# The residual's product taken in the second edge pass, and the last pair without its empty tile

## Chip, cores and metric

The kernel runs on one core of a Trainium2 chip. The metric is device microseconds for one launch, the median of the executions timed.

## Reference

The reference is two layers of a graph network over N = 6250 nodes of 256 floats and 206250 edges. Only the second layer is touched. With `xn` the normalised nodes, it computes

```
# graph branch
scores = sum(q[dst] * k[src]) * scale + edge weight term
out    = segment_softmax(scores) applied to v[src], summed by dst
x_g    = layer_norm(xn + out + (xn @ ws + bs), g1, b1)      # xn @ ws: the product moved
x_g    = layer_norm(x_g + gelu(x_g @ w_ff1) @ w_ff2, g2, b2)
# mixing branch: qkv = rmsnorm(xn) @ w_qkv, softmax over features and over nodes, w_out, rmsnorm
x      = x + x_g + x_mix
# experts: 8 of them, each two relu layers and an output product, mixed by a softmax
x      = x + sum_e p_e * (relu(relu(ln(x) @ W1_e) @ W2_e) @ Wo_e + bo_e)
```

The first layer has, among others, a feed-forward of 1024 hidden units with gelu, whose last pair of tiles is touched as well.

## The kernel before

Everything is float32. Nodes lie in 50 tiles of 128 rows; 6250 rows fill 48 of them, 106 rows of the 49th, and none of the 50th. Most stages work on pairs of tiles (`NG = 25`), so the last pair has one part-filled and one empty tile. Edges, sorted by destination, lie in `C = 1632` chunks of 127. All engines run programs written out by hand, with semaphores between them; nothing is scheduled by a planner, so the order in the source is the order on each engine. The stages, in order of time:

1. First layer's node stage, first edge pass (about 328 to 2376 us of the span).
2. The first layer's feed-forward (`P3`): per pair, TensorE makes 16 products of 256 columns for the hidden units (`hidden`, L1403), ScalarE puts gelu on them (L1860), and TensorE multiplies back tile by tile (`forward`, L1414). Then a selection and the norm of the second layer (`P4`).
3. The second edge pass (`C1` and `C2`, 3103 to about 5175 us). GpSimd issues one indirect DMA per chunk (L1029) that brings 128 rows of the source nodes into a ring of 48 slots; the list of rows for 8 chunks is copied by VectorE (L2197), 16 chunks ahead. In `step`, for each chunk, TensorE spreads the rows of queries over the edges (L1479), VectorE multiplies them with the gathered rows and adds up (L2534, the score), ScalarE weighs a selection matrix with the exponentials (L1892), and TensorE sums the chunk 24 chunks later (L1220), which ScalarE copies out (L1933). TensorE may be two chunks ahead of VectorE's score (`scored`), not more. Every fourth chunk TensorE turns slot numbers (L1464) and VectorE compares them (L2539), and every eighth VectorE builds selections (L2201). One loop iteration is 48 chunks; the loops run over 34 iterations, in `C1` 17.
   Beside it, once every 16 chunks, one tile of nodes is treated (`keys`): in the first half of the pass (`C1`) TensorE multiplies the tile with `w_qkv` (L1515) behind chunk 3 of 16, VectorE splits the result into keys, values and queries behind chunk 7 and finishes the softmax of the queries behind chunk 13, and SyncE brings the turned tile (L850) and stores keys and queries (L853, L860). In the second half (`C2`) the keys come back for the context sum (L1530).
4. The experts' loop (`P6`, from about 5270 us): 25 pairs, software-pipelined. In `body` TensorE runs the 8 experts of pair `g` (`wide_layer` L1678 twice, the output product L1717) and between them the graph and mixing branch of pair `g + 2`: behind expert 1 `residual_and_mix`, which adds four products into each PSUM tile: two with `w_s` (L1608), two with `w_v` (L1610), and the mixing product (L1612). VectorE then adds the bias row `bs` (L2711). ScalarE puts relu on each layer's output, one instruction of 256 columns for each half (L2003), and VectorE mixes the expert's output in (L2808).

A float32 product shows as two records on TensorE, each with its weight load.

Of the kernel before, what the change touches and what calls it, by code (L numbers as in the profile page):

```python
# [21 lines left out]
P = 128  # L22
# [132 lines left out]
def build(nc, a, out):  # L155
    ctx = ExitStack()
    with ctx:
# [20 lines left out]
        t_kv, t_q = table("t_kv", 2 * HID), table("t_q", HID)  # L178

# [143 lines left out]
        mem_exp = flat_nb[0:MEM, 4880:4880 + P]  # L323
        side_var = flat_nb[:, 6496:6512]
# [45 lines left out]
        def col(name, i=0, n=1):  # L370
# [18 lines left out]
        q_st = [sem(f"q_st{j}") for j in range(TRIO)]  # L389
        zeroed = sem("zeroed")  # L390
# [12 lines left out]
                 "ff_ps", "ff_sb", "q_max", "q_exp", "var2_ok", "rstd2_ok", "rstd3_ok"]  # L403
# [29 lines left out]
                "C1": ["mm_b", "ev_b", "hs_ok", "q_max", "q_exp", "res_ok"],  # L433
# [93 lines left out]
        def _(sp):  # L527
# [312 lines left out]
            def keys(it, h, end=False):  # L840

                u, j = TRIO * it + h // 2, h // 2
                if h % 2 == 1:
# [10 lines left out]
                else:  # L854
                    t = u - 2
# [4 lines left out]
                    sp.dma_start(t_q[tile_rows(t), :], turn_q[(j + 2) % TRIO]).then_inc(q_st[(j + 2) % TRIO], 16)  # L860

            def keys_end(it, h):
                keys(it, h, True)
# [12 lines left out]
            def contexts_begin(it, h):  # L876
                if h == 0:
                    keys(it, h)
# [27 lines left out]
            for j in range(TRIO):  # L906
                sp.wait_ge(q_st[j], 16 * (NA if j > 0 else NA - 1))
            carry_rows(2)
# [3 lines left out]
            def load(g):  # L912
                for s in range(2):
# [6 lines left out]
                    sp.dma_start(nbuf(s, 1024, D), t_xn2T[tile_rows(t), :]).then_inc(ld[s], 16)  # L920
# [249 lines left out]
        def _(pe):  # L1170
# [226 lines left out]
            def hidden(g):  # L1397
                need(pe, "P3", "tT_sb", 2 * g + 2)
                for b in range(4):
                    wait(pe, h_sb, g * 4 + b - 3)  # L1400
                    for m in (2 * b, 2 * b + 1):
                        for k in range(KD):
                            last = mm(psB[b // 2][:, (b % 2) * 512 + (m % 2) * P2:(b % 2) * 512 + (m % 2 + 1) * P2],  # L1403
                                      s_w1[:, k, m * P:(m + 1) * P], v_T[:, k, :],
                                      start=(k == 0), stop=(k == KD - 1))
# [101 lines left out]
            def keys(it, cc):  # L1507

                u, j = TRIO * it + cc // 16, cc // 16
                if cc % 16 != 3 or isinstance(u, int) and u < 1:  # L1510
# [1406 lines left out]
```

## Time and profile before

| | us |
|---|---|
| median of 3 runs | 6760.32 |
| lowest and highest | 6754.8, 6762.92 |
| the profiled execution | 6759.98 |
| its span, first to last instruction | 6757.3 |

| stretch, us | length | TensorE busy | VectorE | ScalarE | GpSimd | clock |
|---|---|---|---|---|---|---|
| second half of `C1`, 3620 to 4134 | 514.0 | 468.3 | 386.3 | 277.6 | 383.0 | 1.00 |
| first half of `C2`, 4134 to 4650 | 516.0 | 473.0 | 346.8 | 290.7 | 390.4 | 1.00 |
| inside `P6`, 5720 to 6200 | 480.0 | 474.1 | 221.5 | 200.6 | 83.9 | 1.00 |

Clock is the granted TensorE clock as a share of full speed. A busy engine is not by itself the one that bounds a stage; what each engine waited for says more, and for TensorE the distance from one record's start to the next says more than its length.

### The profile page before, as it was taken

To read this page: it belongs to the slowest core of one execution; us is meant where nothing else is said; L and a number is where in the kernel's file an instruction comes from. 1 tells how busy PE (TensorE), PEld (TensorE's weight loads), DVE (VectorE), ACT (ScalarE), POOL (GpSimd) and SP (SyncE) were. 2 spreads that over 40 slices of the span, in tenths; PEclk is the share of its full clock that TensorE was granted. 3 is DMA by queue.
4 is the path that set the end of the run, shared out by engine and by line. 5 is a ranking of instruction groups with operands and counts; after the bars stand their busy time and mean duration, and the time that the engine had idled before them with its cause. 6 is when DMAs were issued, how large, how long until landed. Compare 5 with 4: busy or idle time off the path is not lost. (4 is left out here: it accounts for less than half of the span.)

```text
span 6757.3 us, 108892 instructions
## 1 busy us (share of the span) xinstructions
PE 5323.5 (79%) x22641; PEld 4070.1 (60%) x22641; DVE 3188.9 (47%) x10797; ACT 2693.6 (40%) x7088; POOL 3672.7 (54%) x4192
## 2 busy tenths in 40 slices
PE   3476767656666669756999999998986699999999
PEld 2244444434444458634777777666665588888888
DVE  8822222211111134545777777666665344444443
ACT  3333333332223222102555555555554244444443
POOL 2377777777777723235777777777774111111110
PEclk6588888888888879858999999999998899999999
DMA  6444444455555533254555555555554211111110
GB/s 141 142 124 125 125 125 124 125 134 138 137 138 137 135 91 106 84 170 139 148 148 147 146 146 146 139 138 139 139 139 84 90 31 30 30 29 30 30 30 6
DMA packets 489465, 744.78 MB, mean 110 GB/s; under 512 B 117334, under 2 KB 372046, under 8 KB 488105
## 3 DMA queue, kind: packets, MB, share of 16 engines
q0 software_dynamic: 171232, 467.42, 25.8%
q1 hardware_dynamic: 317770, 273.29, 16.5%
q14 instruction: 429, 3.51, 0.2%
q8 instruction: 34, 0.56, 0.0%
HBM read 593.23 MB, written 147.19 MB: 110 GB/s over the span
## 5 line engine op out<-in xcount | busy, mean ns | idle before, releaser
L1220 PE MATMUL psB<-reg 128*128 128x257 f32 x4896 | 1544.6, 409 | 363.0 <-DMA reg<-t_hs,sidx 305.2
L1029 POOL DMA_INDIRECT reg<-t_xn,sidx x1632 | 1547.3, 948 | 515.2 <-issue 469.7
L1029 POOL DMA_INDIRECT reg<-t_hs,sidx x1632 | 1550.6, 950 | 502.9 <-issue 477.9
L1220 PEld LDWEIGHTS psB<-reg 128*128 128x128 f32 x4896 | 893.6, 199 | 658.3 <-issue 315.9
L1479 PE MATMUL psA<-reg,fold 128*128 128x257 f32 x3264 | 1008.5, 390 | 137.5 <-DVE nb L2534 129.0
L2201 DVE TENSOR_TENSOR reg<-psT,slot_c 128x1024 f32<-128x1024 f32 x204 | 249.8, 1225 | 1584.4 <-PE psB L1220 1584.0
L2534 DVE SCALAR_TENSOR_TENSOR nb<-psA,reg 128x257 f32<-128x257 f32 x1632 | 665.6, 421 | 498.1 <-DMA reg<-t_xn,sidx 274.8
L1933 ACT COPY reg<-psB 128x257 f32<-128x257 f32 x1630 | 605.6, 372 | 737.3 <-PE psB L1220 714.6
L1220 PE MATMUL psA<-reg 128*128 128x257 f32 x1632 | 556.9, 458 | 401.4 <-DMA reg<-t_hs,sidx 385.2
L1479 PEld LDWEIGHTS psA<-reg,fold 128*128 128x128 f32 x3264 | 592.9, 190 | 327.4 <-DVE nb L2534 224.2
L990 POOL TENSOR_TENSOR nb<-nb,half 128x1 f32<-128x1 f32 x300 | 163.9, 564 | 1061.8 <-DVE nb L2066 1040.6
L1678 PE MATMUL psB<-reg 128*128 128x256 f32 x3200 | 732.0, 380 | 2.2 <-ACT reg L2003 2.2
L1220 PEld LDWEIGHTS psA<-reg 128*128 128x128 f32 x1632 | 339.7, 221 | 576.8 <-issue 405.9
L1892 ACT ACTIVATE reg<-reg,wcol 128x128 f32<-128x128 f32 x1632 | 658.4, 404 | 10.9
L1678 PEld LDWEIGHTS psB<-reg 128*128 128x128 f32 x3200 | 604.0, 190 | 85.6 <-ACT reg L2003 3.0
L2003 ACT ACTIVATE reg<-psB,moe 128x256 f32<-128x256 f32 x800 | 407.9, 560 | 615.0 <-PE psB L1678 615.0
L1835 ACT COPY reg<-psB 128x257 f32<-128x257 f32 x816 | 306.0, 375 | 726.2 <-PE psB L1220 707.0
L1835 ACT COPY reg<-psA 128x257 f32<-128x257 f32 x816 | 304.2, 378 | 635.9 <-PE psA L1220 616.2
L2808 DVE SCALAR_TENSOR_TENSOR reg<-psA,nb,reg 128x256 f32<-128x256 f32 x350 | 166.9, 482 | 647.0 <-PE psA L1717 647.0
L1717 PE MATMUL psA<-reg 128*128 128x256 f32 x1600 | 380.9, 381 | 1.8 <-ACT reg L2003 1.8
L1717 PEld LDWEIGHTS psA<-reg 128*128 128x128 f32 x1600 | 298.0, 190 | 48.7 <-issue 8.3
L2539 DVE TENSOR_SCALAR fold<-psT,piota 128x512 f32<-128x512 f32 x407 | 303.6, 746 | 18.6 <-issue 18.6
(440 smaller groups left out, 6689.2 us busy)
## 6 DMA issues: line engine op xcount, KB each, us to landing
t_sum<-reg SPq DMA_DIRECT2D x408, 128.5 KB
reg<-t_qk SPq DMA_DIRECT2D x1632, 16.1 KB
reg<-t_hs,sidx POOLq DMA_INDIRECT x1632
reg<-t_xn,sidx POOLq DMA_INDIRECT x1632
nb<-in_x SPq DMA_DIRECT2D x100, 128.0 KB, 2.2
nb<-t_xnT SPq DMA_DIRECT2D x100, 128.0 KB
nb<-t_xn2T SPq DMA_DIRECT2D x100, 128.0 KB, 3.7
t_sum<-zrow SPq DMA_DIRECT2D x5, 1285.0 KB
```

The source lines that it names most:

```text
L1029: nc.gpsimd.indirect_dma_start(out=GR[:, slot, 0:D], out_offset=None, in_=table_[:, :], in_offset=bass.IndirectOffsetOnAxis(ap=sidx[:, h, ...
L1220: return mm(psums[:, 0:D1], SEL[:, s, :], GR[:, ring_slot, :], start=True, stop=True)
L1479: mm(psA[cc % 2][:, 0:D1], SELT[:, cc % 8, :], ZQ[:, s, :], start=True, stop=True).then_inc(q_ps, 1)
L1678: last = mm(ps[:, m * P2:(m + 1) * P2], weights[:, e, k, m * P:(m + 1) * P], x[:, k, :], start=(k == 0), stop=(k == KD - 1))
L1717: last = mm(psA[s][:, 0:D], h2_T[:, k, s * P:(s + 1) * P], s_wo[:, e, k, :], start=(k == 0), stop=(k == KD - 1))
L1835: cp(ZS[:, cc % B, :], psZ[cc % 4][:, 0:D1]).then_inc(sum_sb, 1)
L1892: fn(SEL[:, at % B, :], SEL[:, at % B, :], ACT.Copy, scale=wcol[:, (at // B) % 3, at % B:at % B + 1]).then_inc(selw_ok, 1)
L1933: cp(ZS[:, at % B, :], psS[at % 2][:, 0:D1]).then_inc(sum_sb, 1)
L2003: last = fn(to[:, m, :], ps[:, m * P2:(m + 1) * P2], ACT.Relu, bias=moe[:, i + 1, j:j + 1], scale=moe[:, i, j:j + 1])
L2201: tt(SEL[:, (h % 2) * 8:(h % 2) * 8 + 8, :], numbers.unsqueeze(1).to_broadcast([P, 8, P]), slot_c[:, bass.ds(c8, 8)].unsqueeze(2).to_broad ...
L2534: stt(flat_nb[:, 7880 + (cc % 2) * D1:7880 + (cc % 2) * D1 + D1], psA[cc % 2][:, 0:D1], 1.0, GR[:, cc, :], ALU.mult, ALU.mult, accum_out=s ...
L2539: ts(SELT[:, (m % 2) * 4:(m % 2) * 4 + 4, :].rearrange("p a b -> p (a b)"), psT[0][:, :], piota[:, :], None, ALU.is_equal).then_inc(selt_o ...
```

## The change

The product of the tile with `w_s` moves from `residual_and_mix` into `keys` of the second edge pass, behind chunk 11 of 16. VectorE adds `bs` there, behind chunk 14, and SyncE stores the result to a new table `t_self`. In the experts' loop `t_self` is loaded in place of the turned tile, and VectorE adds it in place of `bs`. The turned tile in the pass is now brought later, after both products have read it. The last product of that stretch (the turned maximum of the keys) and the instructions behind it move by some chunks. In the last pair the layers leave out the empty tile: half the columns, or one tile of two.

```diff
         t_kv, t_q = table("t_kv", 2 * HID), table("t_q", HID)
+        t_self = table("t_self", D)
...
+        turn_self = [flat_nb[:, 5008 + j * D:5008 + (j + 1) * D] for j in range(TRIO)]
...
@@ SyncE, second edge pass, keys(it, h)
-                    if not end:
-                        need(sp, "C1", "mm_b", t + 1)
-                        sp.nop(nofuse=True)
-                        sp.dma_start(turn_xT[j], t_xn2T[tile_rows(t + TRIO), :]).then_inc(xT_in[j], 16)
                     need(sp, "C1", "ev_b", t + 1)
                     sp.nop(nofuse=True)
                     sp.dma_start(t_kv[tile_rows(t), :], turn_kv[j]).then_inc(r1_st[j], 16)
                 else:
-                    t = u - 2
+                    t, j = u - 2, (j + 2) % TRIO
...
-                    sp.dma_start(t_q[tile_rows(t), :], turn_q[(j + 2) % TRIO]).then_inc(q_st[(j + 2) % TRIO], 16)
+                    sp.dma_start(t_q[tile_rows(t), :], turn_q[j]).then_inc(q_st[j], 16)
+                    need(sp, "C1", "self_ok", t + 1)
+                    sp.nop(nofuse=True)
+                    sp.dma_start(t_self[tile_rows(t), :], turn_self[j]).then_inc(self_st[j], 16)
+                    if not end:
+                        sp.dma_start(turn_xT[j], t_xn2T[tile_rows(t + TRIO), :]).then_inc(xT_in[j], 16)
...
@@ SyncE, experts' loop, load(g)
-                    sp.dma_start(nbuf(s, 1024, D), t_xn2T[tile_rows(t), :]).then_inc(ld[s], 16)
+                    sp.dma_start(nbuf(s, 1024, D), t_self[tile_rows(t), :]).then_inc(ld[s], 16)
...
@@ TensorE, first feed-forward
-            def hidden(g):
+            def hidden(g, n=P2):
...
-                hidden(g)
-                forward(g, 0)
+                hidden(g, P if last else P2)
+                done = forward(g, 0)
                 if not last:
                     flip_tokens(g + 1)
-                forward(g, 1).then_inc(sg["mm_b"], 2)
+                    done = forward(g, 1)
+                done.then_inc(sg["mm_b"], 2)
...
@@ TensorE, second edge pass, keys(it, cc)
-                pe.wait_ge(xT_in[j], xT_base[j] + 16 * it + (0 if j == 0 else 16))
-                need(pe, "C1", "q_max", u - 1)
...
+                if cc % 16 == 3:
+                    pe.wait_ge(xT_in[j], xT_base[j] + 16 * it + (0 if j == 0 else 16))
+                    need(pe, "C1", "self_ok", u - 1)
...
+                if cc % 16 == 11:
+                    need(pe, "C1", "q_max", u)
+                    for k in range(KD):
+                        last = mm(psT[1][:, 0:D], turn_xT[j][:, k * P:(k + 1) * P], w_s[:, k, :],
+                                  start=(k == 0), stop=(k == KD - 1))
+                    last.then_inc(sg["self_ps"], 1)
...
@@ TensorE, experts' loop
+            def tiles_of(p):
+                return 1 if isinstance(p, int) and p == NG - 1 else 2
...
-                for s in range(2):
-                    for k in range(KD):
-                        mm(psRM[s][:, 0:D], nbuf(s, 1024 + k * P, P), w_s[:, k, :], start=(k == 0), stop=False)
+                for s in range(tiles_of(p)):
                     for k in range(KD):
                         mm(psRM[s][:, 0:D], nbuf(s, 1280 + k * P, P), w_v[:, k, :],
-                           start=False, stop=(k == KD - 1))
+                           start=(k == 0), stop=(k == KD - 1))
...
-            def wide_layer(ps, weights, e, x, done):
+            def wide_layer(g, ps, weights, e, x, done):
+                n = P * tiles_of(g)
...  (also ff_first, ff_second and the experts' output product by tiles_of)
@@ ScalarE: gelu of the first feed-forward and relu of the experts on 128 columns in the last pair
...
@@ VectorE, second edge pass, keys(it, cc)
+                if cc % 16 == 14:
+                    need(v, "C1", "self_ps", t + 1)
+                    wait(v, self_st[j], 16 * (it if j > 0 else it - 1))
+                    tt(turn_self[j], psT[1][:, 0:D], row("bs"), ALU.add).then_inc(sg["self_ok"], 1)
...
@@ VectorE, experts' loop, residual(p)
-                    near(tt(r[s], psRM[s][:, 0:D], row("bs"), ALU.add))
+                    near(tt(r[s], psRM[s][:, 0:D], nbuf(s, 1024, D), ALU.add))
```

How the order moves. TensorE, the loop of `C1`, chunks 11 to 13 of the last 16 of an iteration; `reg` holds selections and gathered rows, `fold` the queries' selections. Before:

```order
L1479 MATMUL psA<-reg,fold 128x257
L1504 REGISTER_ALU
L1220 MATMUL psB<-reg 128x257
L1474 REGISTER_ALU
L1478 REGISTER_ALU
L1479 MATMUL psA<-reg,fold 128x257
L1484 REGISTER_ALU
L1464 MATMUL psT<-ident,slotb 128x128 x4
```

and now, the same chunks:

```order
L1486 MATMUL psA<-reg,fold 128x257
L1511 REGISTER_ALU
L1226 MATMUL psB<-reg 128x257
L1529 MATMUL psT<-w_s,nb 128x256 x2
L1481 REGISTER_ALU
L1485 REGISTER_ALU
L1486 MATMUL psA<-reg,fold 128x257
L1491 REGISTER_ALU
```

Two products of 256 columns stand between the sum behind chunk 11 and the query product of chunk 12. TensorE in the loop of the experts, behind expert 1, where `psT` and `psB` are the two tiles' results. Before:

```order
L1678 MATMUL psB<-reg 128x256 x8
L465 REGISTER_ALU
L1608 MATMUL psT<-w_s,nb 128x256 x2
L1610 MATMUL psT<-w_v,nb 128x256 x2
L1612 MATMUL psT<-w_m,nb 128x256
L1608 MATMUL psB<-w_s,nb 128x256 x2
L1610 MATMUL psB<-w_v,nb 128x256 x2
L1612 MATMUL psB<-w_m,nb 128x256
```

and now:

```order
L1695 MATMUL psB<-reg 128x256 x8
L469 REGISTER_ALU
L1625 MATMUL psT<-w_v,nb 128x256 x2
L1627 MATMUL psT<-w_m,nb 128x256
L1625 MATMUL psB<-w_v,nb 128x256 x2
L1627 MATMUL psB<-w_m,nb 128x256
```

Four products per pair are gone from here. On VectorE the loop of `C1` ends, with the new addition:

```order
L2552 SCALAR_TENSOR_TENSOR nb,scol<-psA,reg 128x257
L2622 TENSOR_TENSOR nb<-psT,rows 128x256
L2552 SCALAR_TENSOR_TENSOR nb,scol<-psA,reg 128x257
L2564 REGISTER_ALU
L2564 TENSOR_TENSOR scb<-scol,ewb 128x16
L133 REGISTER_ALU
L133 COMPARE_AND_BRANCH
```

where L2622, between the scores of chunks 14 and 15, is new and the rest stood there before.

## Rows read from the trace of the kernel before

**Rows 1.** Busy time by stretch: length, then busy us (instructions) of each engine.

```profile
3620.00:4134.00 514.00, 468.27 (x2226) 363.84 (x2225) 386.28 (x1439) 277.64 (x859) 383.01 (x405) 1.00 0.57 146
5720.00:6200.00 480.00, 474.07 (x2273) 410.90 (x2271) 221.54 (x765) 200.56 (x424) 83.89 (x129) 1.00 0.10 30
```

**Rows 2.** The same view for the gathers of L1029 alone.

```profile
3102.80:4153.70 1050.90, 789.57 (x832) 0.99 0.57 146
3780.00:4133.00 353.00, 262.30 (x277) 1.00 0.57 146
4254.00:5101.00 847.00, 640.64 (x677) 1.00 0.57 139
```

**Rows 3.** Waits, 3617 to 4134: who waited for whom, us in total, times, longest.

```profile
POOL reg L1029 <- DVE sidx L2197: 15.3, 28, 1.1
```

**Rows 4.** Waits for gathered rows: 3100 to 3617, then 4134 to 4650.

```profile
DVE nb L2534 <- DMA reg<-t_xn,sidx: 17.6, 15, 2.1
DVE nb L2534 <- DMA reg<-t_xn,sidx: 116.4, 93, 3.2
```

**Rows 5.** Timeline of VectorE: scores of chunks 480, 496, 512; a list's copy.

```profile
3724.78 0.43 DVE L2534 SCALAR_TENSOR_TENSOR nb<-psA,reg 128x257 f32<-128x257 f32 x1
3743.78 0.43 DVE L2534 SCALAR_TENSOR_TENSOR nb<-psA,reg 128x257 f32<-128x257 f32 x1
3763.37 0.43 DVE L2534 SCALAR_TENSOR_TENSOR nb<-psA,reg 128x257 f32<-128x257 f32 x1
...
3786.07 0.17 DVE L2197 COPY sidx<-src_c 128x8 int32 x1 [3.19 <-issue]
```

**Rows 6.** Timeline of TensorE: query products of chunks 12, 13, 0 (of 16).

```profile
3758.25 0.60 PE L1479 MATMUL psA<-reg,fold 128*128 128x257 f32 x2
...
3759.55 0.60 PE L1479 MATMUL psA<-reg,fold 128*128 128x257 f32 x2
...
3762.62 0.70 PE L1479 MATMUL psA<-reg,fold 128*128 128x257 f32 x2 [0.30 <-DVE nb L2534]
```

**Rows 7.** Timeline of VectorE: the scores of chunks 13 and 14.

```profile
3760.19 0.42 DVE L2534 SCALAR_TENSOR_TENSOR nb<-psA,reg 128x257 f32<-128x257 f32 x1 [0.71 <-PE psA L1479]
...
3762.14 0.42 DVE L2534 SCALAR_TENSOR_TENSOR nb<-psA,reg 128x257 f32<-128x257 f32 x1
```

**Rows 8.** VectorE and GpSimd at chunk 816: a list's copy and a gather.

```profile
4149.48 0.35 DVE L2197 COPY sidx<-src_c 128x8 int32<-128x8 int32 x1
4153.90 0.95 POOL L1029 DMA_INDIRECT reg<-t_xn,sidx  x1 [0.30 <-issue]
```

**Rows 9.** Timeline of TensorE in the experts' loop, one iteration.

```profile
6038.95 1.03 PE L1608 MATMUL psT<-w_s,nb 128*128 128x256 f32 x4
6039.81 1.03 PE L1610 MATMUL psT<-w_v,nb 128*128 128x256 f32 x4
```

**Rows 10.** Timeline of the last pair, its begin and its end.

```profile
6707.36 1.97 PE L1678 MATMUL psB<-reg 128*128 128x256 f32 x8
...
6751.29 1.99 PE L1717 MATMUL psA<-reg 128*128 128x256 f32 x8 [1.11 <-ACT reg L2003]
...
6753.01 0.30 SPq L930 DMA_DIRECT2D out<-reg  x1
```

**Rows 11.** Timeline of the first feed-forward's last pair.

```profile
2804.70 7.07 PE L1403 MATMUL psB<-reg 128*128 128x256 f32 x32
...
2811.61 7.07 PE L1414 MATMUL psT<-reg 128*128 128x256 f32 x32
```

**Rows 12.** Groups by form: line, busy us, mean ns of one.

```profile
L2003 ACT ACTIVATE reg<-psB,moe 128x256 f32<-128x256 f32 x800 | 407.9, 560 | 615.0 <-PE psB L1678 615.0
L1966 ACT COPY nb<-psT 128x128 f32<-128x128 f32 x50 | 11.5, 299 | 0.0
L1964 ACT COPY nb<-psB 128x256 f32<-128x256 f32 x50 | 16.1, 380 | 4.8 <-PE psT L1176 4.8
L2711 DVE TENSOR_TENSOR nb<-psB,rows 128x256 f32<-128x256 f32 x25 | 10.3, 412 | 0.0
```

More of the change, by code:

```diff
@@ L389, in build @@
         q_st = [sem(f"q_st{j}") for j in range(TRIO)]
+        self_st = [sem(f"self_st{j}") for j in range(TRIO)]
         zeroed = sem("zeroed")
@@ L402, in build @@
                  "sq_red", "rstd_kv", "v_ok", "dots_ps", "dots_ok", "sum_ok", "res_ok", "tT_ps", "tT_sb",
-                 "ff_ps", "ff_sb", "q_max", "q_exp", "var2_ok", "rstd2_ok", "rstd3_ok"]
+                 "ff_ps", "ff_sb", "q_max", "q_exp", "var2_ok", "rstd2_ok", "rstd3_ok",
+                 "self_ps", "self_ok"]
         sg = {n: sem(n) for n in names}
@@ L432, in build @@
                 "P4": ["xT_ps", "xT_sb", "var_ok", "rstd_ok", "xn_ok", "mm_a", "ev_a", "sum_ok"],
-                "C1": ["mm_b", "ev_b", "hs_ok", "q_max", "q_exp", "res_ok"],
+                "C1": ["mm_b", "ev_b", "hs_ok", "q_max", "q_exp", "res_ok", "self_ps", "self_ok"],
                 "C2": ["q_max", "q_exp", "mm_a"],
@@ L1509, in keys @@
                 u, j = TRIO * it + cc // 16, cc // 16
-                if cc % 16 != 3 or isinstance(u, int) and u < 1:
+                if isinstance(u, int) and u < 1:
                     return
-                pe.wait_ge(xT_in[j], xT_base[j] + 16 * it + (0 if j == 0 else 16))
-                need(pe, "C1", "q_max", u - 1)
-                for k in range(KD):
-                    last = mm(psT[1][:, 0:3 * HID], turn_xT[j][:, k * P:(k + 1) * P], w_qkv[:, k, :],
-                              start=(k == 0), stop=(k == KD - 1))
-                last.then_inc(sg["mm_b"], 1)
+                if cc % 16 == 3:
+                    pe.wait_ge(xT_in[j], xT_base[j] + 16 * it + (0 if j == 0 else 16))
+                    need(pe, "C1", "self_ok", u - 1)
+                    for k in range(KD):
+                        last = mm(psT[1][:, 0:3 * HID], turn_xT[j][:, k * P:(k + 1) * P], w_qkv[:, k, :],
+                                  start=(k == 0), stop=(k == KD - 1))
+                    last.then_inc(sg["mm_b"], 1)
+                if cc % 16 == 11:
+                    need(pe, "C1", "q_max", u)
+                    for k in range(KD):
+                        last = mm(psT[1][:, 0:D], turn_xT[j][:, k * P:(k + 1) * P], w_s[:, k, :],
+                                  start=(k == 0), stop=(k == KD - 1))
+                    last.then_inc(sg["self_ps"], 1)
             def keys_end(it, cc):
                 keys(it, cc)
-                if cc == 43:
+                if cc == 47:
                     need(pe, "C1", "hs_ok", NT)
-                    need(pe, "C1", "q_max", NT)
+                    need(pe, "C1", "self_ok", NT)
                     tr(psT[1][:, 0:P], kmax[:, :], ident[:, :]).then_inc(pe_one, 1)
@@ L1639, in ff_second @@
                     pe.wait_ge(bo_ok, 2 * p - 2)
-                for s in range(2):
+                for s in range(tiles_of(p)):
                     for m in range(K1):
@@ L1713, in body @@
                         pe.wait_ge(l2_sb, n + 1)
-                        for s in range(2):
+                        for s in range(tiles_of(g)):
                             wait(pe, lo_ok, n * 2 + s - 1)
@@ L1911, in tops_end @@
                 tops(it, cc)
[L1912 removed]
+                if cc == 31:
                     act.wait_ge(dve_one, 9)
@@ L2000, in rectified @@
                 act.wait_ge(ready, g * EX + e + 1)
+                n = P if isinstance(g, int) and g == NG - 1 else P2
                 for m in range(KD):
                     j = e * KD + m
-                    last = fn(to[:, m, :], ps[:, m * P2:(m + 1) * P2], ACT.Relu,
+                    last = fn(to[:, m, 0:n], ps[:, m * P2:m * P2 + n], ACT.Relu,
                               bias=moe[:, i + 1, j:j + 1], scale=moe[:, i, j:j + 1])
@@ L2660, in _ @@
                     link(nc.vector.tensor_copy(w_m2[:, :], psT[1][:, 0:D]))
+            for j in range(TRIO):
+                v.wait_ge(self_st[j], 16 * (NA if j > 0 else NA - 1))
             v.wait_ge(flag_in, 32)
```

55 lines of the change are left out of this document (27 added, 28 removed).

## The prediction

> **What bounds the kernel now.** I read the busy time by stretch first, then who waited for whom, then the timeline, since the change takes work from one stage and puts it into another.
>
> In the experts' loop TensorE is busy 474.07 of 480.00 us at full clock, and the next engine less than half [rows 1]. TensorE's records follow each other without a gap: the four records of the product with `w_s` take 6039.81 - 6038.95 = 0.86 us until the next begins, 0.2155 us each [rows 9]. Whatever leaves this loop is time gained, as long as what waits for it comes from later in the same iteration.
>
> The second edge pass looks as if GpSimd bounded it. Where it is free, 677 gathers take 847.00 us, 1.251 us each, so 16 chunks take 20.02 us [rows 2]. In `C2` VectorE waits 116.4 us for gathered rows in 516 us [rows 4], the mark of a stage that is fed too slowly. In the second half of `C1` it is different. The gathers come at 353.00 / 277 = 1.274 us [rows 2], GpSimd waits 15.3 us for VectorE's lists [rows 3], and the view has no wait of VectorE for gathered rows; all of `C1` before it has 17.6 us [rows 4]. So TensorE and VectorE, tied to each other chunk by chunk, are already the bound there, by a little. The timeline says how little: 16 chunks take 3763.37 - 3743.78 = 19.59 us, or 19.00 us in the first third of an iteration (3724.78 to 3743.78); the last third, from 3763.37 to the list's copy at 3786.07, takes 22.7 us, as VectorE waits 3.19 us for nothing but its own instructions at the loop's turn [rows 5]. An iteration of 48 chunks takes 61.5 us against 60.1 us of gathers. The straight stretch has 0.43 us to spare per 16 chunks, and the turn overdraws it.
>
> **The change part by part.** My sum goes against the profiled execution, 6759.98 us; the median of the runs is 0.3 us above it.
>
> *The product added to the pass.* Four records of 256 columns, 0.86 us [rows 9], behind chunk 11 of every tile. Does TensorE wait there anyway? VectorE's score of chunk 13 begins at 3760.19, after 0.71 us of waiting for TensorE [rows 7], whose product began at 3759.55 and takes 0.60 [rows 6]. So VectorE is held by TensorE just behind the new product. From chunk 13 VectorE leads: its score of 14 begins at 3762.14 [rows 7], and TensorE's product of the next chunk 0 waits for it (0.30 us) and begins at 3762.62 [rows 6]. The chain thus goes TensorE 11, 12, 13, VectorE 13, 14, TensorE 0, and 0.86 us put between 11 and 12 shift all of it. Nothing covers it: 19.59 + 0.86 = 20.45 us is above the gathers' 20.02. 50 tiles make 43.1 us.
>
> *The addition on VectorE.* A sum of 256 columns out of PSUM takes 0.41 us [rows 12]. It stands behind the score of 14, which is what TensorE waits for, and VectorE waits again for TensorE a chunk later; in a straight stretch it costs nothing. At the loop's turn VectorE is itself the late one, and what stands ahead of the 3.19 us is added to them: 14 turns by 0.41, 5.7 us. Bounds: 0, and all 50 tiles, 20.6.
>
> *What the pass takes in.* The early wait for gathers is slack that is used up first. Its bounds are 0 and the 17.6 us of rows 4; most of it falls ahead of the first tiles and I take 5. At the end, the list for chunks 832 on was copied at 4149.48, while gather 832 (832 come before it) was issued at 4153.90 [rows 2, 8]: 4.4 us more. GpSimd is then behind by 43.1 + 5.7 - 5 - 4.4 = 39.4 us, and cannot make it up, since `C2` runs at its pace. The bounds give 43.1 - 17.6 - 4.4 = 21 and 43.1 + 20.6 - 4.4 = 59.
>
> *Waits and DMAs.* TensorE's new wait for `q_max` at chunk 11 is on what VectorE does behind chunk 7, four chunks back; the wait for `self_ok` at chunk 3 is on chunk 14 of the tile before. Behind both stand the next query products and the sums, but I expect neither to bind. On VectorE the wait for the sum holds the next scores; TensorE is two chunks past by then. SyncE gets one store of 128 KB per tile, and the load of the turned tile moves behind it, half a tile later. Its data is wanted 33 chunks on, some 40 us. Queued behind are the next query rows; the load and stores by SyncE at even groups are four short issues. I take 0 for this, and 0 to 5 as bounds. The added traffic is 128 KB in 20 us beside 146 GB/s [rows 1], 4% more.
>
> *The experts' loop.* 8 records fewer per pair, 1.72 us, in 25 pairs: -43.1 us. The waits that could eat it are those that start ahead of the product and end behind it. Of these, VectorE's shares for `turn_shares` are made at the start of the iteration, some ten us ahead. The chain from the mixing product over VectorE, the fetch and ScalarE to the next flips begins behind the removed work, and shifts with it. VectorE's addition keeps its form, and the load its size. Bounds: -46 (the first pairs run below full clock) and -30.
>
> *The last pair in its front part.* One tile fewer: two records of the mixing product and four with `w_v` (1.3 us), 16 records at half the columns (1.7) and 8 fewer in the second feed-forward product (1.7), in the loop that TensorE bounds: -4.7 us.
>
> *The last pair's experts.* Now 6753.01 - 6707.36 = 45.65 us to the store [rows 10], 8 experts of 24 records at 0.2155, 41.4 us, and waits. With one tile each expert has 16 records of 128 columns and 4 of 256, 2.6 us by columns. But relu then shows: a pair of 256-column instructions takes 1.02 us (0.56 and its predecessor's distance) [rows 12], and going from 256 to 128 columns takes 0.08 us off a copy (380 to 299) [rows 12], so a pair takes some 0.83. One expert becomes: first product set 0.86, 0.2 to ScalarE, 0.83 relu, then the output product 0.86, while the next expert's relu goes on beside it: about 2.85 us. 8 of them, 1.9 at the start and 1.5 for shares and biases are 26.5: -19 us. Bounds: -15 and -23.
>
> *The first feed-forward.* Of the last pair's `hidden`, 2811.61 - 2804.70 = 6.91 us [rows 11], half goes, and half of the `forward` behind it: -6.9 us. Both lie on the way to the end of the stage. ScalarE has to follow at 0.86 us per two instructions instead of 1.72, which the half width allows nearly; -5 at worst.
>
> Sum: 39.4 - 43.1 - 4.7 - 19 - 6.9 = -34.3; 6759.98 - 34.3 = 6725.7, so **6726 us**.
>
> **Rivals.**
>
> *A: GpSimd hides the product.* If the gathers bound `C1`, the pass costs nothing, and the time is 6759.98 - 73.7 = 6686. For it: GpSimd waits only 15.3 us for VectorE in 517 us. Against it: VectorE has no waits for rows in that stretch, and 0.43 us of slack cannot take 0.86. This is also where a rule of the Trainium skill points ("Perfetto Trace Analysis", section "Identifying the Most-Contended Engine"): TensorE's headroom is to be judged by the share of weight loading, not by matmul busy time. Here that share is 363.84 of 514.00 us, 71% [rows 1], so by it there would be room for the product and the time would be as in A; the chain through rows 6 and 7 is why I don't follow it. Chance 0.10.
>
> *B: the experts' loop gives back half.* TensorE arrives 1.72 us earlier and meets a chain that doesn't shift with it, for instance loads or the fetch of the next pair. 21 us of the gain stay out: 6747. Against it: nothing but TensorE is above half busy there [rows 1]. Chance 0.08.
>
> *C, slower: the turn of the loop.* VectorE pays 3.19 us at each turn [rows 5], with nothing to wait for, so it is the cost of getting its instructions. Both loops of `C1` grow. If the longer program of TensorE brought it such a stall too, in series with VectorE's, and VectorE's doubled, 13 turns by 6.4 us add 83 us: 6809. It makes the kernel slower from 48 us on, 3.7 us per turn. Against it: the growth is three additions on VectorE's side and six products on TensorE's, and TensorE shows no such wait at the turn now. Chance 0.06.
>
> **How the numbers follow.** The forecast has 0.76, with 6703 to 6745 as its own range: the pass 18 less or 20 more, the rest some 8 either way. What a measurement of this kernel can tell from no change is 0.2%, 13.5 us, so faster means under 6747. Faster: nearly all of the forecast, A and part of B, 0.84. The same: the rest of B, the forecast's upper edge and weak forms of C, 0.10. Slower: C, 0.06. A single range for 8 in 10 goes from 6700 to 6753; it leaves out most of A and C.
>
> **What would show it.** In `C1` 16 chunks should take about 20.4 us and an iteration 64.5; GpSimd should wait for lists much more than 15.3 us per 517, and VectorE for rows hardly at all. The pass should end about 39 us later after its begin, with `C2` at 1.251 us per gather as before. In the experts' loop an iteration should be 1.7 us shorter. The last pair should take some 26 us, with TensorE waiting for relu. I am wrong at the root if gathers in `C1` still come at 1.27 us (then A), if an iteration in the experts' loop shrinks by less than 1.5 us, or if the turn costs VectorE more than the 3.2 us it does.

## The result and the profile after

| | before | after |
|---|---|---|
| median, 8 runs each | 6760.64 us | 6784.47 us |
| ratio, 95% interval | | 1.0036 (1.0025 to 1.0047) |
| profiled execution's span | 6757.3 us | 6782.3 us |
| first score of the second pass | 3110.1 | 3105.1 |
| score of chunk 816, first of `C2` | 4149.6 | 4238.2 |
| last score | 5163.6 | 5248.2 |
| from there to the end | 1593.7 | 1534.1 |

The forecast was 6726 us and faster; the kernel became slower by 24 us, beyond the range's upper end of 6753. The table says where: `C1` takes 1133.1 us in place of 1039.5, 93.6 more, and everything behind the pass 59.6 less. The gains are there for the most part (59.6 us of the 73.7 forecast), and the price of the pass, 2143.0 - 2053.5 = 89.5 us, is more than twice the 39.4 forecast.

In the changed kernel the lines have moved: the score is L2552 (was L2534), the gather L1035 (L1029), the list's copy L2215 (L2197), the query product L1486 (L1479), the sum L1226 (L1220), the new product L1529, the new addition L2622. First the straight stretch, which is the part of an iteration away from its turn. On VectorE, the scores of chunks 496 and 512 with what stands ahead of the second:

```profile
3794.05 0.43 DVE L2552 SCALAR_TENSOR_TENSOR nb<-psA,reg 128x257 f32<-128x257 f32 x1
...
3814.16 0.18 DVE L2564 TENSOR_TENSOR scb<-scol,ewb 128x16 f32<-128x16 f32 x1
3814.40 0.17 DVE L2215 COPY sidx<-src_c 128x8 int32 x1
3814.51 0.43 DVE L2552 SCALAR_TENSOR_TENSOR nb<-psA,reg 128x257 f32<-128x257 f32 x1
```

That is 20.46 us for 16 chunks; 20.45 was forecast from 19.59 in [rows 5]. The third stretch of the same iteration ends at the turn of the loop, on VectorE (start, duration, instruction, idle time ahead of it and what ended it):

```profile
3834.10 0.41 DVE L2552 SCALAR_TENSOR_TENSOR nb<-psA,reg 128x257 f32<-128x257 f32 x1
3834.44 0.08 DVE L2552 DVE_READ_ACCUMULATOR nb<-psA,reg 128x1 f32 x1
3834.65 0.18 DVE L2564 TENSOR_TENSOR scb<-scol,ewb 128x16 f32<-128x16 f32 x1
3838.37 0.17 DVE L2215 COPY sidx<-src_c 128x8 int32 x1 [3.55 <-issue]
3840.69 0.43 DVE L2552 SCALAR_TENSOR_TENSOR nb<-psA,reg 128x257 f32<-128x257 f32 x1 [2.14 <-issue]
...
3842.44 0.43 DVE L2552 SCALAR_TENSOR_TENSOR nb<-psA,reg 128x257 f32<-128x257 f32 x1 [0.31 <-PE psA L1486]
```

There are two waits for nothing but instructions, 3.55 and then 2.14 us, before the first score. The same place of the kernel before, of which [rows 5] shows only the first wait, goes on like this:

```profile
3786.26 0.43 DVE L2534 SCALAR_TENSOR_TENSOR nb<-psA,reg 128x257 f32<-128x257 f32 x1
3786.62 0.08 DVE L2534 DVE_READ_ACCUMULATOR nb<-psA,reg 128x1 f32 x1
3786.62 0.42 DVE L2534 SCALAR_TENSOR_TENSOR nb<-psA,reg 128x257 f32<-128x257 f32 x1
3786.96 0.08 DVE L2534 DVE_READ_ACCUMULATOR nb<-psA,reg 128x1 f32 x1
3788.51 0.75 DVE L2539 TENSOR_SCALAR fold<-psT,piota 128x512 f32<-128x512 f32 x1 [1.46 <-issue]
```

So the second wait was there before, but behind two scores, which gave TensorE two chunks to go on with. Now it stands ahead of them. TensorE of the changed kernel at the same turn:

```profile
3835.75 0.59 PE L1226 MATMUL psB<-reg 128*128 128x257 f32 x2
3841.18 1.23 PE L1486 MATMUL psA<-reg,fold 128*128 128x257 f32 x2 [4.83 <-DVE nb L2552]
...
3847.02 0.60 PE L1486 MATMUL psA<-reg,fold 128*128 128x257 f32 x2
```

and all engines in a stretch behind the wait (length, busy us and instructions of TensorE, its weight loads, VectorE, ScalarE and GpSimd, then TensorE's clock):

```profile
3841.20:3845.20 4.00, 4.00 (x10) 2.48 (x11) 2.50 (x6) 0.67 (x2) 3.09 (x4) 0.50 0.87 207
```

TensorE idles 4.83 us (1.8 to 2.4 at the turns of before) and then runs at a granted clock of 0.50, the lower of its two levels: the pair of records takes 1.23 us, and 0.60 again some six microseconds later. VectorE's scores of chunks 1, 2, 3 and 4 are 1.40, 2.77 and 2.45 us apart there, where straight stretches have 1.01, 1.48 and 2.03. The waits over 517 us (3617 to 4134, who waited for whom: us in total, times, longest) show it in sum, where [rows 3] had 15.3 us for GpSimd's wait:

```profile
POOL reg L1035 <- DVE sidx L2215: 77.3, 43, 5.2
...
PE psA L1486 <- DVE nb L2552: 45.1, 30, 5.2
...
DVE sidx L2215 <- issue: 27.9, 8, 3.8
DVE nb L2552 <- issue: 17.3, 8, 2.3
```

and the gathers (length, busy us and instructions of GpSimd, clock, DMA share, GB/s), to be read against [rows 2]:

```profile
3780.00:4133.00 353.00, 232.17 (x246) 0.97 0.54 135
4254.00:5101.00 847.00, 640.56 (x678) 0.99 0.57 139
```

In `C1` a gather comes every 1.435 us, and in `C2` every 1.249 as before. From the first of the 13 turns to the last, an iteration of 48 chunks takes 68.5 us on average, 6.8 more than the 61.7 of the kernel before: 2.6 are the three products, 4.2 are the turn. 13 turns by 4.2 us are some 55 us.

Behind the pass, a stretch of the experts' loop and the last pair:

```profile
5720.00:6200.00 480.00, 473.92 (x2270) 410.19 (x2268) 232.44 (x803) 205.50 (x434) 91.59 (x140) 1.00 0.11 31
```

Rows of after, in order of time (the last pair begins at 6750.25):

```profile
5932.89 1.03 PE L1625 MATMUL psT<-w_v,nb 128*128 128x256 f32 x4
...
5988.81 1.03 PE L1625 MATMUL psT<-w_v,nb 128*128 128x256 f32 x4
...
6750.25 1.14 PE L1695 MATMUL psB<-reg 128*128 128x128 f32 x8
...
6755.70 1.98 PE L1695 MATMUL psB<-reg 128*128 128x128 f32 x16
...
6758.65 1.53 PE L1695 MATMUL psB<-reg 128*128 128x128 f32 x12
...
6775.47 0.81 ACT L2021 ACTIVATE reg<-psB,moe 128x128 f32<-128x128 f32 x2 [1.25 <-PE psB L1695]
...
6778.06 0.30 SPq L936 DMA_DIRECT2D out<-reg  x1
```

An iteration is 5988.81 - 5932.89 = 55.92 us long. In the kernel before, the product with `w_v` at 6039.81 [rows 9] was preceded by this one:

```profile
5982.18 1.03 PE L1610 MATMUL psT<-w_v,nb 128*128 128x256 f32 x4
```

That is 57.63 us, so an iteration lost 1.71 us; 1.72 was forecast. The loop is as full as it was in [rows 1]. The last pair takes 6778.06 - 6750.25 = 27.8 us (45.65 in [rows 10]), one expert 2.95.

### The profile page after: what moved, and what is told of

It is laid out like the page before. It is cut to its first block and busy times, and to the rows that moved or that the text cites. A ratio compares the mean times of both kernels' runs of the same rounds, so it can differ in the third digit from the quotient of the medians.

```text
span 6782.3 us, 108994 instructions
## 1 busy us (share of the span) xinstructions
PE 5340.1 (79%) x22593; PEld 4087.0 (60%) x22593; DVE 3215.0 (47%) x10847; ACT 2684.8 (40%) x7088; POOL 3668.9 (54%) x4192
## 5 line engine op out<-in xcount | busy, mean ns | idle before, releaser
L1035 POOL DMA_INDIRECT reg<-t_xn,sidx x1632 | 1544.3, 946 | 607.6 <-issue 462.1
L1226 PE MATMUL psB<-reg 128*128 128x257 f32 x4896 | 1563.6, 414 | 342.4 <-DMA reg<-t_hs,sidx 285.8
L1035 POOL DMA_INDIRECT reg<-t_hs,sidx x1632 | 1550.8, 950 | 502.9 <-issue 474.3
L1226 PEld LDWEIGHTS psB<-reg 128*128 128x128 f32 x4896 | 908.5, 202 | 638.8 <-issue 285.2
L1486 PE MATMUL psA<-reg,fold 128*128 128x257 f32 x3264 | 1019.8, 394 | 164.3 <-DVE nb L2552 156.1
L2552 DVE SCALAR_TENSOR_TENSOR nb<-psA,reg 128x257 f32<-128x257 f32 x1632 | 674.2, 422 | 580.8 <-PE psA L1486 294.6
L1226 PE MATMUL psA<-reg 128*128 128x257 f32 x1632 | 567.2, 466 | 399.7 <-DMA reg<-t_hs,sidx 383.5
L1486 PEld LDWEIGHTS psA<-reg,fold 128*128 128x128 f32 x3264 | 601.3, 193 | 349.0 <-DVE nb L2552 244.3
L1695 PE MATMUL psB<-reg 128*128 128x256 f32 (+1 forms) x3200 | 718.8, 376 | 2.4 <-ACT reg L2021 2.4
L1226 PEld LDWEIGHTS psA<-reg 128*128 128x128 f32 x1632 | 348.4, 226 | 575.3 <-issue 408.2
L2021 ACT ACTIVATE reg<-psB,moe 128x256 f32<-128x256 f32 (+1 forms) x800 | 403.8, 555 | 601.4 <-PE psB L1695 600.8
```

The source lines that it names most:

```text
L1035: nc.gpsimd.indirect_dma_start(out=GR[:, slot, 0:D], out_offset=None, in_=table_[:, :], in_offset=bass.IndirectOffsetOnAxis(ap=sidx[:, h, ...
L1226: return mm(psums[:, 0:D1], SEL[:, s, :], GR[:, ring_slot, :], start=True, stop=True)
L1486: mm(psA[cc % 2][:, 0:D1], SELT[:, cc % 8, :], ZQ[:, s, :], start=True, stop=True).then_inc(q_ps, 1)
L1695: last = mm(ps[:, m * P2:m * P2 + n], weights[:, e, k, m * P:(m + 1) * P], x[:, k, 0:n], start=(k == 0), stop=(k == KD - 1))
L2021: last = fn(to[:, m, 0:n], ps[:, m * P2:m * P2 + n], ACT.Relu, bias=moe[:, i + 1, j:j + 1], scale=moe[:, i, j:j + 1])
L2552: stt(flat_nb[:, 7880 + (cc % 2) * D1:7880 + (cc % 2) * D1 + D1], psA[cc % 2][:, 0:D1], 1.0, GR[:, cc, :], ALU.mult, ALU.mult, accum_out=s ...
```

## The experiments

**The theories.** VectorE waits at the loop's turn for nothing but its own instructions, and with the change this costs more. Why? *Place* (theory P in the expectations): instructions come in blocks, and the loop's head moved within its block, since 7 instructions were added ahead of it. This is what the two traces suggest: counting register instructions and the read of the accumulator behind each score, the second wait stands behind the 10th instruction of the loop before and behind the 3rd after, 7 apart. *Work* (theory W): the turn is longer because of what the change put into it (product, addition, waits). For the first there is a rule. The Trainium skill ("Runtime: NRT & Kernel Launch", section "Instruction fetch mechanics") says that most engines hold two blocks of 256 instructions, fetched one after the other, and that a taken branch to a block no longer held has to wait for its fetch. The 256 in the expectations below is from there; e7 and e8 test it.

The kernel before was timed again beside each of the four groups of experiments; its medians there lie between 6753.0 and 6772.2 us, so ratios to it, taken on the same chip, are compared, and beyond them the stages of the traces. The first score falls anywhere from 3100.6 to 3115.6 by the run, so the stages are measured from it. `C1` is the time from the first score to that of chunk 816; "pass" goes to the last score, "rest" from there to the end. The last column is the time from the start of the branch that closes VectorE's loop to the next instruction, over the 13 turns.

| run | ratio (95%) | `C1` | pass | rest | branch to next instruction at the turn |
|---|---|---|---|---|---|
| before | 1 | 1039.5 | 2053.5 | 1593.7 | 2.8 to 3.4 |
| after | 1.0036 | 1133.1 | 2143.0 | 1534.1 | 2.8 to 3.6 |
| e1 | 1.0071 (1.0055, 1.0088) | 1091.4 | 2105.2 | 1594.5 | 2.9 to 3.2 |
| e2 | 0.9988 (0.9978, 0.9997) | 1020.0 | 2043.2 | 1593.9 | 0.3 |
| e3 | 0.9902 (0.9885, 0.9918) | 1043.5 | 2055.9 | 1533.7 | 0.3 |
| e4 | 0.9888 (0.9872, 0.9905) | 1037.1 | 2046.9 | 1533.3 | no turn |
| e5 | 0.9954 (0.9937, 0.9970) | 1021.3 | 2043.6 | 1574.6 | 0.3 |
| e6 | 0.9965 (0.9951, 0.9980) | 1085.7 | 2098.0 | 1535.5 | 0.3 |
| e7 | 0.9896 (0.9880, 0.9913) | 1043.5 | 2056.8 | 1534.4 | 0.3 |
| e8 | 0.9980 (0.9971, 0.9990) | 1094.7 | 2107.3 | 1533.0 | 2.8 to 3.7 |
| e9 | 0.9893 (0.9876, 0.9909) | 1019.6 | 2043.9 | 1544.4 | 0.3 |
| e10 | 0.9887 (0.9871, 0.9904) | 1019.7 | 2042.7 | 1534.5 | 0.3 |

**e1 and e2: the kernel before, its loop moved by 7 and by 11 instructions.** Nothing else is changed; the added instructions run once, ahead of the loop, and each waits for a count long reached.

```diff
             body(0, keys_begin)
+            for _ in range(7):                 # e2: 11
+                v.wait_ge(lk_ps, 3)
+                v.nop(nofuse=True)
             ch.groups(NA - 1, lambda it: body(it, keys), peel=1, start=1)
```

> The kernel before, with seven wait instructions on VectorE (each on a count long reached) put ahead of the loop of C1, so that the loop's first instruction stands where it stands in the changed kernel; nothing else differs. Theory P (place): VectorE's instructions come in blocks, and the loop's head now lies 3 instructions ahead of a block's end, where it lay 10 ahead (the second wait at the turn in the trace of after comes behind the 3rd, in that of before behind the 10th). Then the turn should cost as in the changed kernel: the score of chunk 0 comes 6 to 6.5 us after that of chunk 15 in place of 4.2, TensorE idles over 4 us there, its clock falls for some microseconds, and an iteration takes 65.5 us in place of 61.5: 6800 to 6815 us. Theory W (work): the turn got longer because of the added product, addition and waits. Then this kernel is as before, 6760.

> The kernel before with eleven such instructions: the loop's head now lies one instruction behind the start of a block. Theory P: the second wait (1.5 us before the selection behind chunk 1) is gone, the first (3.2 us) stays, an iteration takes about 60.2 us, which is the gathers' own pace: 6740 to 6748. Theory W: 6760, as before.

e1 took 6813.94 us, 1.0071: seven instructions that do nothing cost 49 us. Its turn is the changed kernel's, on VectorE and then TensorE:

```profile
3819.85 0.17 DVE L2197 COPY sidx<-src_c 128x8 int32 x1 [3.25 <-issue]
3822.59 0.43 DVE L2534 SCALAR_TENSOR_TENSOR nb<-psA,reg 128x257 f32<-128x257 f32 x1 [2.56 <-issue]
```

```profile
3823.08 1.23 PE L1479 MATMUL psA<-reg,fold 128*128 128x257 f32 x2 [4.62 <-DVE nb L2534]
```

All 13 turns have a second wait, of 2.0 to 2.6 us. *Work* is out: this kernel has no product, addition or wait of the change. e2 took 6755.29, 0.9988. Here my expectation missed: only the second wait was to go, and both went. VectorE at its turn:

```profile
3772.61 0.17 DVE L2197 COPY sidx<-src_c 128x8 int32 x1 [0.47 <-issue]
3773.06 0.43 DVE L2534 SCALAR_TENSOR_TENSOR nb<-psA,reg 128x257 f32<-128x257 f32 x1 [0.27 <-DMA reg<-t_xn,sidx]
```

The score now waits for gathered rows, and `C1` takes 1020.0 us, 20.0 for 16 chunks, which is the gathers' pace (20.02): GpSimd bounds all of `C1` here.

**e3 and e4: the changed kernel, its loop moved by 4, and written out.**

```diff
             body(0, keys_begin)
+            for _ in range(4):
+                v.wait_ge(lk_ps, 3)
+                v.nop(nofuse=True)
             ch.groups(NA - 1, lambda it: body(it, keys), peel=1, start=1)
```

```diff
-            ch.groups(NA - 1, lambda it: body(it, keys), peel=1, start=1)
-            body(NA - 1, keys)
+            for it in range(1, NA):
+                body(it, keys)
```

> The changed kernel with four such instructions, which puts the loop's head one instruction behind the start of a block. Theory P: the second wait at the turn (2.1 us) is gone, TensorE idles under 3 us and keeps its clock, an iteration takes 63.5 to 64.5 us in place of 68.6, 13 turns: 6715 to 6730, which is where the prediction stood. Theory W: 6784, as the changed kernel.

> The changed kernel with VectorE's loop of C1 written out 14 times, so that VectorE has no turn there; the other engines keep their loops. Theory P: both waits at the turn are gone, 48 chunks take 3 x 20.45 = 61.4 us throughout, and the whole is 94 us less, 6690. If straight code cannot be brought fast enough either, waits of 1 to 3 us appear every few chunks and it gains less than half of this. Theory W: what is late at the turn stays late, 6784 to 6770.

e3 took 6698.06 us and e4 6687.33 (6690 was expected). Four instructions that do nothing take 1.3% off the changed kernel, and turn it from slower into 1% faster than the kernel before. e3's turn, on VectorE:

```profile
3785.81 0.21 DVE L2215 COPY sidx<-src_c 128x8 int32 x1 [0.47 <-issue]
3786.01 0.43 DVE L2552 SCALAR_TENSOR_TENSOR nb<-psA,reg 128x257 f32<-128x257 f32 x1
```

It beat its expectation (6715 to 6730) for the reason that e2 did: the first wait went too. Without any turn on VectorE, in e4, 16 chunks of `C1` take 20.33 us on average (1037.1 over 51, single ones up to 20.6). That GpSimd does not hide all of the product is settled with this: 20.33 is above the gathers' 20.02.

**e7 and e8: how far a block reaches.** The loop's head of the changed kernel lies 3 instructions ahead of a block's end. 169 or 199 such instructions, put into the first edge pass, move it to 3 - 169 + 256 = 90 or 3 - 199 + 256 = 60 ahead of one.

```diff
             ch.groups(NI - 1, lambda it: body(it, mix), peel=1, start=NA + 1)
+            for _ in range(169):               # e8: 199
+                v.wait_ge(lk_ps, 2)
+                v.nop(nofuse=True)
             body(NI - 1, mix_end)
```

> The changed kernel with 169 wait instructions on VectorE in the first edge pass, where VectorE has nothing to do: the loop's head of C1 then lies 90 instructions ahead of the end of a block of 256. The loop's body is 336 instructions, so it touches two blocks. Theory B (two blocks stay): no fetch at the turn, 0.3 us from the branch to the next instruction, 6698 as e3. Rival N (only the nearness of a block's end to the head matters): also 6698, so this run is the pair to e8.

> The same with 199 instructions: the head lies 60 instructions ahead of a block's end, and 60 + 256 = 316 is less than 336, so the body touches three blocks. Theory B: the fetch is back at each turn, 3.3 us from the branch to the next instruction, but no second wait (60 instructions last longer than a block takes to come), so TensorE idles under 3 us and keeps its clock: an iteration of 64 us, 13 turns by 2.5 us, 6725 to 6735. Rival N: 6698, as e7.

Their turns, first e7, then VectorE and TensorE of e8:

```profile
3846.62 0.23 DVE L2215 COPY sidx<-src_c 128x8 int32 x1 [0.45 <-issue]
```

```profile
3886.00 0.17 DVE L2215 COPY sidx<-src_c 128x8 int32 x1 [3.66 <-issue]
```

```profile
3886.68 0.70 PE L1486 MATMUL psA<-reg,fold 128*128 128x257 f32 x2 [2.82 <-DVE nb L2555]
```

e7 is e3 again (0.9896 beside 0.9902), e8 is 0.9980: *B* holds and *N* falls. The body has 336 instructions (288 of the program and the 48 reads of the accumulator). With 90 + 256 = 346 it lies in two blocks, and no turn has the wait; with 60 + 256 = 316 it touches a third, and all 13 turns have it. So the rule of the Trainium skill cited above ("Runtime: NRT & Kernel Launch", section "Instruction fetch mechanics") agrees with the runs: it puts the limit at 336 - 256 = 80 instructions, and e7 and e8 have it between 60 and 90. The other runs fit: 10 and 3 ahead (before; e1 and after) wait, 255 ahead (e2 and e3) do not. The loop of `C2`, whose turns show 0.3 us in both kernels, fits too: by the counts of the program it starts 175 (before) and 156 (after) instructions ahead of a block's end, with a body of 271.

The table of DMA queues has the packets that brought instructions, of all engines together (packets, MB, share); here after, e3, e7 and e8:

```profile
q14 instruction: 445, 3.65, 0.2%
```

```profile
q14 instruction: 380, 3.11, 0.1%
```

```profile
q14 instruction: 381, 3.12, 0.2%
```

```profile
q14 instruction: 446, 3.65, 0.2%
```

In each pair 65 packets of 8192 bytes separate the kernel with the wait from the one without, 5 for each of 13 turns. Before and e2 have 429 and 364, again 65 apart. Between two kernels with nearly the same code, this one line of the page tells whether a loop fetches its body again.

I had e8 at 6725 to 6735. In the terms of that expectation, 0.9980 of 6765.0, it is at 6751, as a turn costs 3.9 us of `C1` (1094.7 - 1043.5 = 51.2, over 13) where I took 2.5. At the turn of e8 in the rows TensorE kept its clock after 2.82 us of idling; at 6 of the 13 turns, after 2.1 to 2.9 us, records at the lower clock followed, which I had excluded. The 3.9 us hold both, the wait and this clock.

**e5: the last pair alone.** The kernel of e2 with the empty tile left out, in the code of the change (shown above), and the product left in the experts' loop (`for s in range(tiles_of(p))` around both its products).

> The kernel of e2_before_shift11 (6755) with the last pair's empty tile left out everywhere, and the product left where it was. By the trace of the changed kernel the first feed-forward's end came 5 us earlier and the last pair's experts took 17.6 us less; with 1.3 us for the products with w_v and the mixing product and some 2 us for the front part's feed-forward, this kernel should take 6755 - 26 = 6729 (6725 to 6735). Rival: the pair's relu instructions, which show once TensorE has half the work, eat half of it in this order too, 6742.

0.9954 against e2's 0.9988. The rest is 1593.9 - 1574.6 = 19.3 us shorter. Of this the last pair's experts are 17.8 (as in the trace of after), so the front part of the last pair is worth 1.5 us, not 4.7; as a difference of different runs, whose rest is 1593.7 to 1594.5 where nothing in it was changed, it is good to about a microsecond. The rival had half of the gain eaten. The ratio does not exclude it (6742 would be 0.9966, inside 0.9937 to 0.9970); the 17.8 us of the trace, for 19 forecast, do.

**e6: the product twice.**

```diff
                 if cc % 16 == 11:
                     need(pe, "C1", "q_max", u)
-                    for k in range(KD):
+                    for k in (0, 1, 0, 1):
```

> The kernel of e3_after_shift4 (6698) with the product in the second edge pass issued twice, 8 records of 0.2155 us per tile in place of 4; the second pair adds to the result, so t_self holds twice the product. Theory S (slack): C1 may run 14 us behind the gathers before GpSimd has to wait (the lag of the scores behind the gathers grows from 5.6 to 19.4 us and stays there), and the first 0.86 us per tile used up just this, so the pass grew by only 13 us. The second 0.86 us then costs its full length: 50 x 0.86 = 43 us, 6741. Rival L: each product costs the pass the same 13 us, 6711. Rival G: GpSimd bounds C1 and hides it, 6698 to 6702.

The expectation has one thing wrong that does not touch the time: the second pair starts the sum anew (`start` at `k == 0`), so `t_self` holds the product once. The pass is 2098.0 - 2055.9 = 42.1 us longer than e3's, 0.84 per tile: theory S. The first 0.86 us per tile costs e3 only 12.7 us against e2, the second its whole length. `C1` has a stock: the scores may fall some 14 us further behind the gathers before GpSimd has to wait. From a gather's start to its score's start, e2 has 5.4 us at chunk 48 and 5.7 at chunk 780, and e3 5.6 and 19.1. And the straight stretch had 0.43 us to spare per 16 chunks, 20.02 of the gathers against 19.59. The first product used up nearly all of both. The kernel before, with its waits at the turns, stood at 16.9 us at chunk 780: its turns had used up most of the stock already.

**e9 and e10: the product in `C2`.** There the gathers leave 3.2 us free in 16 chunks (20.02 us, against 16.84 where `C2` has rows in store and catches up). The product goes behind chunk 5, into a free part of another PSUM tile, and the addition behind chunk 7; SyncE loads the turned tile again. In e10 the last store of `t_self` is issued inside the last iteration instead of behind all stores of the pass.

```diff
             def contexts(it, cc, last=False):                       # TensorE, C2
                 t, j = TRIO * it + cc // 16 - 52, cc // 16
+                if cc % 16 == 5:
+                    pe.wait_ge(sel_ok, NGR + it * GPI + cc // 8 - 1)
+                    pe.wait_ge(xT_in[j], xT_base[j] + 16 * it + (-16 if j == 0 else 16))
+                    need(pe, "C2", "self_ok", t)
+                    for k in range(KD):
+                        last_ = mm(psB[1][:, 768:1024], turn_xT[j][:, k * P:(k + 1) * P], w_s[:, k, :],
+                                   start=(k == 0), stop=(k == KD - 1))
+                    last_.then_inc(sg["self_ps"], 1)
```

> The product with w_s taken out of C1 and made in C2 instead, behind chunk 5 of 16, with the addition of bs behind chunk 7; SyncE loads the turned tile a second time for it and stores t_self there; the last pair without its empty tile; VectorE's loop of C1 placed as in e2_before_shift11. C2 takes 16.84 us for 16 chunks where it is not fed by the gathers and 20.02 where it is, so 0.86 us on TensorE and 0.41 on VectorE fit into what it waits for. Theory S: the pass costs nothing against e2 (2043 us from the first to the last score), and the time is 6755 - 5 - 60 = 6690. Rival D: the second load of the turned tiles and the longer chain of a chunk slow the gathers or the last chunks, 0.1 us per 16 chunks upwards, 6695 to 6705; then it is no better than e3.

> The kernel of e9_product_in_c2 with one step moved: SyncE stores the last tile's t_self behind the last whole group's query rows instead of behind all stores of sums at the pass's end. In the trace of e9 the pass itself cost nothing (2043.9 us against 2043.2 in e2), but from the last score to the end there were 1544.4 us in place of 1533.7 in e3, with GpSimd's wait for SyncE before the carries 9 us longer (78.7 against 69.6). Theory Q: SyncE's queue held the chain behind this late store, and the 10 us come back: ratio 0.988 to 0.989, 6683 us in the terms of e2 and e3. Rival D: the rest is the price of the added loads and stores, and nothing changes, 0.990.

The pass costs nothing in e9, as theory S had it: 2043.9 us against 2043.2. The rest is 10.7 us longer than in e3, which neither theory had. GpSimd's wait for SyncE ahead of the carries, in e3, e9 and e10:

```profile
POOL tidx L1054 <- SPq L500: 69.6, 1, 69.6
```

```profile
POOL tidx L1067 <- SPq L500: 78.7, 1, 78.7
```

```profile
POOL tidx L1068 <- SPq L500: 69.6, 1, 69.6
```

One store behind the queue of sums held up the carries by 9 us. e10 has them back in the stages (1534.5), as theory Q had it; the ratios of e9 and e10 alone would not tell them apart. The ratios of e4, e9 and e10 (0.9888, 0.9893, 0.9887) lie within each other's intervals, so which of the three is best isn't settled. e10 has the shortest span of all runs, 6677.9 us, but also began its pass earliest, 10.5 us ahead of e3 and 13.2 ahead of e2. Each beats both kernels, before by 1.1% and after by 1.5%.

## Why the prediction was wrong

- *The straight stretch of the pass* was right: 20.46 us for 16 chunks against 20.45.
- *The turn of the loop* is the step that failed, twice. The forecast put 0.41 us on it, VectorE's addition "ahead of the 3.19 us"; with it the turn grew by 4.2 us on average over 13 turns. (The forecast counts 14 turns in this term and 13 under rival C; the trace has 13.) And it read the 3.19 us rightly as "the cost of getting its instructions", but took this as a constant of the turn. It depends on where the loop's 330 instructions lie in blocks: 7 more instructions ahead of it cost 0.7% (e1), 4 more take 1.3% off (e3 against after). The last words of the prediction name the sign to look for ("if the turn costs VectorE more than the 3.2 us it does"), and this is what came.
- *Rival C* had the place and the sign, but not the mechanism: VectorE's wait doubled and a stall of TensorE's own in series with it, for 83 us. VectorE's waits grew from 3.19 + 1.46 to 3.55 + 2.14 us and did not double; what counts is that both now stand ahead of the first score. TensorE has no stall of its own; it shows the wait for VectorE and the lower clock behind it. C's case against itself, "the growth is three additions on VectorE's side", counts the wrong thing: 7 instructions ahead of the loop decided it, and 0.06 was too low for a wait whose cause was named and not understood.
- *The pass as a whole*: 39.4 us forecast, 89.5 measured. Of `C1`'s 1133.1 us, 1043.5 remain when no turn fetches (e3), 51.2 more come with the first wait (e8, where the lower clock at 6 turns is in it), and 38.4 more with the second wait and the lower clock at all 13 (after). Measured without any such waits, e3 against e2, the product costs the pass 12.7 us, where the forecast has 43.1 less 9.4 taken in, 33.7 us: a second term mis-sized, in the other direction, and hidden by the first.
- *Rival A* falls as it stood: where nothing else disturbs, 16 chunks take 20.33 us, above the gathers' 20.02 (e4). The rule on the share of weight loading that was cited with it (the Trainium skill, "Perfetto Trace Analysis", section "Identifying the Most-Contended Engine") had pointed to A; with 71% weight loading there was still no room for the whole product (20.33 us above 20.02). But e2 shows it half right: the kernel before would be bound by its gathers throughout, had its turn not overdrawn them. That TensorE and VectorE "are already the bound there, by a little" was true through the turn alone; 19.59 us in the straight stretch are under 20.02. The 14 us of stock and the 0.43 us per 16 chunks are what the sum lacked once the turn is set right; together they are worth 43.1 - 12.7 = 30 us.
- *The experts' loop*: 1.71 us per iteration, 1.72 forecast. In sum the product gave 59.6 - 19.3 = 40.3 us of 43.1, within the bounds given. Rival B is out.
- *The last pair*: experts 17.8 us for 19 (an expert takes 2.95 us for 2.85, a pair of relu instructions 0.81 for 0.83). The parts that the forecast names for one expert add up to 2.75 us, not 2.85, and 8 by 2.85 with 1.9 and 1.5 are 26.2, not 26.5; neither moves the term by more than 1.2 us. The front part gave about 1.5 us for 4.7, a term mis-sized threefold; why is open.
- *The first feed-forward*: from the last pair's `hidden` to the end of its last product, rows of after (start, duration, line):

```profile
2806.31 3.73 PE L1410 MATMUL psB<-reg 128*128 128x128 f32 x32
2809.88 3.62 PE L1420 MATMUL psT<-reg 128*128 128x256 f32 x16
```

7.2 us in place of 14.0 by [rows 11], 6.8 less for 6.9. The first score came 5.0 us earlier, as the stretch began 1.6 us later in this run.

The measured terms are 89.5 - 40.3 - 1.5 - 17.8 - 5.0 = +24.9 us, against 25.0 between the spans. They must add up so, as 40.3 and 1.5 are themselves differences of stages. Against the forecast the pass came out 50.1 us worse and all other terms together 9.1 us, and 6726 + 59 = 6785.

Open is how a kernel with the change would have done with its loop's head where it was, 10 instructions ahead of a block's end; that position was run only for the kernel before.

## To carry to other kernels

Where an engine waits at a loop's turn for "issue" alone, count its instructions, with register instructions, waits and accumulator reads. On VectorE here, every turn fetched where the distance from the loop's head to its block's end + 256 was less than the body, and a few idle instructions ahead of the loop, or a body written out, took the wait away. Do this before judging a change that adds or removes instructions on that engine; otherwise the change is charged, or credited, with the move of its loop. And before a cost is put into a stage, measure both stocks of that stage, the pace that the feeding engine leaves free and how far the consumer may fall behind: the first microsecond may be nearly free where the second costs all of itself.

## What the runs showed of the hardware

- A turn whose target is not held costs VectorE 2.8 to 3.7 us from the branch to the next instruction, and 0.3 where it is held. Where the block ends 3 or 10 instructions on, a second wait of 1.3 to 2.6 us follows (1.3 to 1.8 in before, 2.0 to 2.6 in e1 and after); at 60 (e8) there is none. The fetch shows as 5 packets of 8192 bytes per turn in the queue of instructions.
- The read of the accumulator behind a score counts as an instruction in these blocks: with it the shift of 7 between the two traces and the limit between e7 (90 + 256) and e8 (60 + 256) come out; e8's 316 would hold the 288 without it.
- After 4.0 to 5.2 us of idling, at all 13 turns of after and of e1, TensorE had records at the lower of its two clocks for the next 3 to 6.6 us (0.50 granted; a record of 257 columns takes 635 ns in place of 380). After 2.1 to 3.0 us, in e8, at 6 of 13 turns; after 1.8 to 2.4 us, in the kernel before, at the first two of 13. In e3, where it idled 0.30 us, no turn had them. So a stall of an engine beside it was followed by TensorE's lower clock, and not at a sharp length of idling: 2.14 us had it in e8, and 3.03 us had not.
